# The fifth matmul of a query block, on half of the array's rows and in pairs

## The edit

The fifth matmul of a block (`w1` with the low part of the 64 query rows) has a product only in 64 of its 128 rows that matters: the high part of the weights. It now takes only 64 rows. It is moved behind the sixteen other matmuls of a pair of banks: a rope block takes rows 0 to 63 of `w1`, and a folded block takes rows 64 to 127 of a new array `w1_up` with the high part there. Both banks of a pair are signalled behind these four. `start` is set for the first block of a bank alone and `stop` for the last. To make room in memory, the two `kv` buffers share one allocation, `squares` is gone and its values go to `wa_raw`, and `hi_tmp` is half as large; the gain of `kv` is loaded twice.

```diff
@@ -75,10 +75,11 @@
 
         q0 = [sb(f"q0{i}", [P, QC]) for i in range(2)]
         q1 = [sb(f"q1{i}", [P, QC]) for i in range(2)]
-        kv = [sb(f"kv{i}", [KVR, KC]) for i in range(2)]
+        kv_both = sb("kv", [P, KC])
+        kv = [kv_both[KVR * i:KVR * (i + 1), :] for i in range(2)]
         wo = [sb(f"wo{i}", [P, 4, D]) for i in range(2)]
         head_t = [sb(f"head_t{i}", [P, 384]) for i in range(2)]
-        hi_tmp = sb("hi_tmp", [P, 2, 256], F32R)
+        hi_tmp = sb("hi_tmp", [P, 256], F32R)
         gains = sb("gains", [P, 3])
         gscale = sb("gscale", [P, 2])
 
...
@@ -294,8 +295,9 @@
                 c = h * (ND + VD)
                 pe.transpose(tp[:, 0:128], q0[gp][:, h * QK:h * QK + ND], ident[:, :])
                 pe.transpose(tp[:, 128:256], q1[gp][:, h * QK:h * QK + ND], ident[:, :])
-                pe.transpose(tp[:, 256:320], kv[gp][:, c:c + ND], ident[0:64, 0:64])
-                pe.transpose(tp[:, 320:384], kv[gp][:, c + ND:c + ND + VD], ident[0:64, 0:64]).then_inc(turned, 1)
+                one = ident[KVR * gp:KVR * (gp + 1), KVR * gp:KVR * (gp + 1)]
+                pe.transpose(tp[:, 256:320], kv[gp][:, c:c + ND], one)
+                pe.transpose(tp[:, 320:384], kv[gp][:, c + ND:c + ND + VD], one).then_inc(turned, 1)
 
             def fold(n, j):
                 i = STEPS * n + j
...
@@ -392,7 +394,8 @@
                 fv = fold_ps[:, :, :, :].rearrange("p a h r -> p a (h r)")
                 nc.scalar.activation(w["w0_hi"][:, bass.ds(FOLD + g * 256, 256)], fv[:, 0, :], ACT.Copy)
                 nc.scalar.activation(w["w1"][0:64, bass.ds(FOLD + g * 256, 256)], fv[0:64, 1, :], ACT.Copy)
-                nc.scalar.activation(hi_tmp[64:128, 1, :], fv[64:128, 1, :], ACT.Copy).then_inc(nope_hi, 1)
+                nc.scalar.activation(w["w1_up"][64:128, bass.ds(g * 256, 256)], fv[64:128, 1, :], ACT.Copy)\
+                    .then_inc(nope_hi, 1)
 
             def split_out(m):
                 act.wait_ge(folded, m + 1)
...
@@ -408,7 +411,7 @@
 
                 act.wait_ge(projected, 2 * i + tl + 1)
                 for k, (c, m) in enumerate([(0, QR), (QR, KVR)]):
-                    nc.scalar.activation(squares[:, tl, c:c + m], a_ps[tl][:, c:c + m], ACT.Square,
+                    nc.scalar.activation(wa_raw[:, tl, c:c + m], a_ps[tl][:, c:c + m], ACT.Square,
                                          accum_out=sumsq[:, tl, k:k + 1]).then_inc(squares_done, 1)
 
             def roots(i):
...
@@ -501,7 +504,8 @@
                 fv = fold_ps[:, :, :, :].rearrange("p a h r -> p a (h r)")
                 cols = bass.ds(FOLD + g * 256, 256)
                 lo(w["w0_lo"][:, cols], fv[:, 0, :], w["w0_hi"][:, cols])
-                lo(w["w1"][64:128, cols], fv[64:128, 1, :], hi_tmp[64:128, 1, :]).then_inc(nope_done, 1)
+                lo(w["w1"][64:128, cols], fv[64:128, 1, :], w["w1_up"][64:128, bass.ds(g * 256, 256)])\
+                    .then_inc(nope_done, 1)
 
             def out_low(m):
                 dve.wait_ge(out_hi, m + 1)
...
@@ -731,6 +735,11 @@
 
         @block.tensor
         def _(pe):
+            def block_of(hf, k, m):
+
+                col = (4 * hf + k // 2) * 256 + m * P if k % 2 == 0 else 2048 + (8 * hf + k // 2 * 2 + m) * P
+                return slice(col, col + P)
+
             def queries(c, hf, first):
 
                 u = 2 * c + hf
@@ -747,18 +756,21 @@
                     else:
                         pe.wait_ge(nope_copied, 4 * u + g - 1)
                     for m in range(2):
-                        if k % 2 == 0:
-                            col = (4 * hf + g) * 256 + m * P
-                        else:
-                            col = 2048 + (8 * hf + 2 * g + m) * P
                         out = banks[k % 4][:, m, :]
-                        cols = slice(col, col + P)
-                        pe.matmul(out, w["w0_hi"][:, cols], q_split[:, 0, :], start=True, stop=False)
+                        cols = block_of(hf, k, m)
+                        pe.matmul(out, w["w0_hi"][:, cols], q_split[:, 0, :], start=(m == 0), stop=False)
                         pe.matmul(out, w["w0_lo"][:, cols], q_split[:, 0, :], start=False, stop=False)
                         pe.matmul(out, w["w0_hi"][:, cols], q_split[:, 1, :], start=False, stop=False)
                         pe.matmul(out, w["w1"][:, cols], q_split[:, 2, :], start=False, stop=False)
-                        mm = pe.matmul(out, w["w1"][:, cols], q_split[:, 3, :], start=False, stop=True)
-                    mm.then_inc(q_bank, 1)
+                    if k % 2 == 1:
+                        for m in range(2):
+                            rope_cols, nope_col = block_of(hf, k - 1, m), (8 * hf + 2 * g + m) * P
+                            lower = pe.matmul(banks[(k - 1) % 4][:, m, :], w["w1"][0:64, rope_cols],
+                                              q_split[0:64, 3, :], start=False, stop=(m == 1))
+                            upper = pe.matmul(banks[k % 4][:, m, :], w["w1_up"][64:128, nope_col:nope_col + P],
+                                              q_split[64:128, 3, :], start=False, stop=(m == 1))
+                        lower.then_inc(q_bank, 1)
+                        upper.then_inc(q_bank, 1)
 
             def scores(c, hf, first):
 
...
@@ -1442,6 +1454,7 @@
             sb = lambda name, shape, dt=F32R: ctx.enter_context(nc.sbuf_tensor(name, shape, dt))
             w = {
                 "w0_hi": sb("w0_hi", [P, 4096]), "w0_lo": sb("w0_lo", [P, 4096]), "w1": sb("w1", [P, 4096]),
+                "w1_up": sb("w1_up", [P, 2048]),
                 "n_hi": sb("n_hi", [P, NH // 2, D]), "n_lo": sb("n_lo", [P, NH // 2, D]),
                 "z_stored": ctx.enter_context(nc.semaphore("z_stored")),
             }
```

More of the change, by code:

```diff
@@ L95, in prepare @@
         z = sb("z", [P, 2, QA])
-        squares = sb("squares", [P, 2, QR + KVR])
         sumsq = sb("sumsq", [P, 2, 2])
@@ L173, in group @@
                         .then_inc(group_in[gp], 16)
-                sp.dma_start(kv[gp][:, :], w_kvb[:, bass.ds(g * KC, KC)]).then_inc(group_in[gp], 16)
+                sp.dma_start(kv[gp], w_kvb[:, bass.ds(g * KC, KC)]).then_inc(group_in[gp], 16)
             def output_rows(g, gp):
@@ L218, in _ @@
             sp.dma_start(gains[64:128, 1:2], g_qa[P:QR, :]).then_inc(gains_in, 16)
-            sp.dma_start(gains[0:64, 2:3], g_kva).then_inc(gains_in, 16)
+            for half in range(2):
+                sp.dma_start(gains[64 * half:64 * half + 64, 2:3], g_kva).then_inc(gains_in, 16)
             group(0, 0)
@@ L371, in rope_high @@
                     last = nc.scalar.activation(
-                        hi_tmp[64:128, 0, x * P:(x + 1) * P].rearrange("r (h f) -> r h f", h=4),
+                        hi_tmp[64:128, x * P:(x + 1) * P].rearrange("r (h f) -> r h f", h=4),
                         qv[64:128, :, ND + x * HR:ND + (x + 1) * HR], ACT.Copy)
@@ L465, in _ @@
         def _(dve):
-            dve.wait_ge(gains_in, 64)
+            dve.wait_ge(gains_in, 80)
             nc.vector.tensor_scalar(gscale[:, :], gains[:, 0:2], QK ** -0.5, None, ALU.mult).then_inc(gs_done, 1)
@@ L479, in scale_group @@
                 nc.vector.tensor_scalar(q1[gp][:, :], q1[gp][:, :], gscale[:, 1:2], None, ALU.mult).then_inc(qkv_scaled, 1)
-                nc.vector.tensor_scalar(kv[gp][:, :], kv[gp][:, :], gains[0:64, 2:3], None, ALU.mult)\
+                nc.vector.tensor_scalar(kv[gp], kv[gp], gains[KVR * gp:KVR * (gp + 1), 2:3], None, ALU.mult)\
                     .then_inc(qkv_scaled, 1)
@@ L495, in rope_lo @@
                               qv[64:128, :, ND + x * HR:ND + (x + 1) * HR],
-                              hi_tmp[64:128, 0, x * P:(x + 1) * P].rearrange("r (h f) -> r h f", h=4))
+                              hi_tmp[64:128, x * P:(x + 1) * P].rearrange("r (h f) -> r h f", h=4))
                 last.then_inc(rope_done, 1)
```

## The computation

```python
q_c = rmsnorm(hidden_states @ w_qa, g_qa)              # 192 latent features
q = (q_c @ w_qb).reshape(b, s, NH, QK).transpose(0, 2, 1, 3)   # 32 heads, 128 + 64
q_nope, q_rope = (q[..., :ND], q[..., ND:])
k_c = rmsnorm(k_c, g_kva)                              # 64 latent features
kst = (k_c @ w_kvb).reshape(b, s, NH, ND + VD).transpose(0, 2, 1, 3)
k_nope, v = (kst[..., :ND], kst[..., ND:])
...
q_rope = q_rope * cos + rotate_half(q_rope) * sin
scores = jnp.einsum('bhqd,bhkd->bhqk', query, key_s) * scaling
attn = jax.nn.softmax(scores, axis=-1)
out = jnp.einsum('bhqk,bhkd->bhqd', attn, v)
```

## Where the time went without the edit

| what | value |
|---|---|
| median of 3 runs | 1255.67 us |
| span of the profiled execution | 1253.6 us |
| TensorE busy | 1190.0 us (95%) |
| VectorE busy | 688.2 us (55%) |
| ScalarE busy | 444.6 us (35%) |
| GpSimd busy | 237.7 us (19%) |
| each of the five query matmul lines, 512 times | 145.3 to 145.8 us, 284 to 285 ns of one |
| `heads<-rot` transfers, 256 of 128 KB | 2.5 us from issue to landing |
| granted TensorE clock, 190 to 1060 us (attention) | 0.99 |

### Its profile

How to read it: one execution, slowest core, us unless ns; L and a number is a source line. 1 busy time by engine, 2 the same in 40 slices (tenths; PEclk the granted TensorE clock), 3 DMA queues, 4 the chain that set the end, 5 groups by cost and what they waited for, 6 DMA issues and landing times. The chain is left out here.

```text
span 1253.6 us, 24809 instructions
## 1 busy us (share of the span) xinstructions
PE 1190.0 (95%) x8128; PEld 962.7 (77%) x8128; DVE 688.2 (55%) x1077; ACT 444.6 (35%) x930; POOL 237.7 (19%) x401
## 2 busy tenths in 40 slices
PE   6999965999999999999999999999999995799998
PEld 5888845778888788887888877888878873577776
DVE  2555524565666666566655656656666566423333
ACT  4778733332332323333233323333233222122221
POOL 2121102111221112221112211122111212022220
PEclk9999968999999999999999999999999997889999
DMA  7776522322213232132321232212232125135443
GB/s 202 226 206 208 175 59 52 86 49 82 75 44 100 53 86 75 44 89 64 86 75 44 78 74 82 79 44 75 67 87 74 46 78 153 37 101 146 145 128 116
DMA packets 102598, 118.80 MB, mean 95 GB/s; under 512 B 23323, under 2 KB 71970, under 8 KB 102438
## 3 DMA queue, kind: packets, MB, share of 16 engines
q1 hardware_dynamic: 93030, 101.78, 29.7%
q10 hardware_dynamic: 9536, 16.65, 4.6%
HBM read 60.71 MB, written 24.12 MB: 68 GB/s over the span
## 5 line engine op out<-in xcount | busy, mean ns | idle before, releaser
L897 POOL TENSOR_TENSOR rot<-rot_a,rot_b 128x512 f32<-128x512 f32 x128 | 165.8, 1296 | 668.3 <-DVE rot_b L925 668.3
L806 PE MATMUL o_ps<-n_hi,c_hi 128*128 128x512 f32 x512 | 205.4, 401 | 0.0
L808 PE MATMUL o_ps<-n_hi,c_lo 128*128 128x512 f32 x512 | 201.9, 394 | 0.0
L807 PE MATMUL o_ps<-n_lo,c_hi 128*128 128x512 f32 x512 | 201.9, 394 | 0.0
L925 DVE TENSOR_TENSOR rot_a<-bank,tab 128x512 f32<-128x512 f32 x128 | 88.5, 691 | 197.9 <-PE bank L760 197.9
L756 PE MATMUL bank<-q_split,w_hi 128*128 128x256 f32 x512 | 145.8, 285 | 9.3 <-DVE q_split L913 9.3
L849 ACT ACTIVATE heads<-bank 64x512 f32<-64x512 f32 x128 | 75.8, 592 | 209.1 <-PE bank L760 209.1
L859 ACT ACTIVATE c_hi<-bank 128x512 fp32r<-128x512 f32 x128 | 76.5, 597 | 200.7 <-PE bank L793 200.7
L757 PE MATMUL bank<-q_split,w_lo 128*128 128x256 f32 x512 | 145.4, 284 | 0.0
L758 PE MATMUL bank<-q_split,w_hi 128*128 128x256 f32 x512 | 145.3, 284 | 0.0
L759 PE MATMUL bank<-q_split,w 128*128 128x256 f32 x512 | 145.3, 284 | 0.0
(11 more groups left out here) (147 smaller groups left out, 1949.7 us busy)
## 6 DMA issues: line engine op xcount, KB each, us to landing
heads<-rot SPq DMA_DIRECT2D x256, 128.0 KB, 2.5
x_in<-in_x SPq DMA_DIRECT2D x16, 512.0 KB, 6.0
wo<-in_L_attn_w_o SPq DMA_DIRECT2D x8, 1024.0 KB, 5.6
x_res<-in_x SPq DMA_DIRECT2D x16, 512.0 KB, 4.3
s_x<-x_out SPq DMA_DIRECT2D x16, 512.0 KB, 3.2
out<-y ACTq DMA_DIRECT2D x32, 256.0 KB, 3.3
x<-s_x ACTq DMA_DIRECT2D x28, 256.0 KB, 3.1
b_rows<-s_lora_bf SPq DMA_DIRECT2D x100, 32.0 KB, 2.0
```

Of the source, the lines that this page charges most:

```text
L806: pe.matmul(o_ps[:, tl, :], c_hi[:, j, toks], w["n_hi"][:, n, :], start=(n == 0), stop=False)
L807: pe.matmul(o_ps[:, tl, :], c_hi[:, j, toks], w["n_lo"][:, n, :], start=False, stop=False)
L808: mm = pe.matmul(o_ps[:, tl, :], c_lo[:, j, toks], w["n_hi"][:, n, :], start=False, stop=(n == 15))
L897: nc.gpsimd.tensor_tensor(rot[:, :, g, :], rot_a[g % 2][:, :, :], rot_b[g % 2][:, :, :], ALU.add).then_inc(rope_added, 1)
```

## Expected

TensorE was taken to bound the attention. Per half chunk, -0.24 us of queries and +0.7 us of waiting scores gave +0.46 us, times 32 = +15 us, shaded to +11 us: 1267 us, range 1248 to 1288.

## Timing with the edit

New time over old: 1.0339, so slower.

The kernel takes 1298.02 us in the median (1296.94 to 1298.95, 4 runs) against 1256.07 us before: ratio 1.0339, 95% interval 1.0318 to 1.0359. That is 42 us slower, and outside the forecast's range.

A forecast was written before the change was run, and what follows sets the result against it.

The forecast's parts named there:

- Late release: End of a half chunk's queries: both banks signalled 1.2 us later against 0.4 us slack; scores wait 0.8 us, about 0.7 net.
- Pairs side by side: Query matmuls: two half-row pairs running side by side take 0.24 us instead of 0.48, removing 0.24 us per pair of banks.
- The cost of changing the tiling: Queries, each pair of banks: 0.08 us extra into half rows and 0.10 us out, leaving some 0.06 us gain.
- The sum: Attention, per half chunk: -0.24 + 0.7 = +0.46 us, times 32 = +15 us, shaded towards cheaper switches to +11 us.
- Reuse of the banks inside the queries and the preparation: Banks are reused 2.2 us or more after release, enough for two 0.69 us rope operations; the preparation should not move.

## Review

### Why the prediction was wrong

The main cause of the outcome: the change made the kernel 42 us slower (1256.07 to 1298.02 us) by two costs. The larger one is the late signal of the last rope bank of each half chunk (a half chunk is 256 tokens and 16 heads, and there are 32). With the fifth matmuls on all 128 rows but in their new place the kernel took 1280.7 us against 1254.22 us for the kernel before beside it, 26.5 us. The other is the change of the array's tiling, into half rows and back, 128 visits in all, each with two half-row pairs (two matmuls on 64 rows each, one for either bank): with the half rows on top of that it is 1298.02 us, 17.3 us more. The forecast had the first at 22 us and the second as a gain of 8 us; the first was foreseen, the second is where it failed.

- **Late release: right, its size a little small.** The forecast was that both banks of the last pair of a half chunk are signalled at the end of the queries, 1.2 us later, that the chain through VectorE, GpSimd and eight transfers had 0.4 us of slack, and that the scores wait about 0.7 to 0.8 us. From the first output matmul behind the queries to the scores it took 9.27 us before and 10.07 us after, 0.80 us more. With the last pair of banks of each half chunk put back to its old order and signals, the wait in front of the scores vanished but for the first, and the kernel took 1269.23 us. The 26.5 us are 0.83 us for each half chunk; in the profile of that kernel the queries take 9.59 us as before, and the stretch to the scores 10.03 us and not 9.27. What was not seen beforehand is that 0.2 us of this delay show at the weighing already (it starts 5.89 us behind the first output matmul and not 5.66), probably since VectorE's softmax stands behind the last rope; that does not add, because the scores wait for the transfers anyway.
- **Pairs side by side: right, but not by its evidence.** The forecast was that a half-row pair costs 0.12 us, as one full matmul does, because the column tiles of the weighing run two at a time. But there 32 records take 3.67 us, some 0.22 us for a pair, which is what two full matmuls cost: these records show no gain, and no row had shown that half rows do better: that was luck. The two halves start within 0.01 us of each other, and with 512 columns in each half in place of 256 the step from pair to pair grew from 0.23 to 0.34 us, by one half's columns (0.11 us) and not by two. A visit with one pair took 0.74 us where a visit with two took 0.87 us, so a pair adds 0.13 us. The Trainium skill, page "TensorE: Matmul & The Clock Gate", section "Part 3: Packing small matmuls — row/col tiling", has matmuls in distinct row groups run at the same time; by that rule, the trace agrees.
- **The cost of changing the tiling: the step that failed.** The prediction took 0.08 us for going in and 0.10 us for coming out, 0.18 us for a visit against 0.24 us saved. Each of these is only one half of one switch. As the timeline reads, a switch has two parts: the engine starts the first matmul of the new tiling 0.09 us late, and its weight load, which otherwise hides under the matmul ahead of it, stands open for 0.11 us and makes that first matmul's step longer. The prediction took its prices from the switches between full rows and column tiles around the weighing and the scores. At the entry it read the late start and not the longer first step, which lies inside a merged row of 32 matmuls (the first two of them last 0.43 us, the others 0.38, so 0.05 us more); at the exit it read the longer step behind the first output matmul and not the late start (the last scores matmuls start at 622.42 and the output at 622.73, 0.31 us apart where the steps of the scores are 0.22). With both parts these very records give some 0.34 us, more than the 0.24 saved. The weight loads show both at once: in one tiling they are 0.11 to 0.12 us apart, across a switch 0.32 us, 0.20 us extra, in and out alike. With a second visit for each pair of banks and the same matmuls the kernel took 1343.77 us, 45.8 us more for 128 visits, 0.36 us each. So going in and out costs some 0.38 us against the 0.24 saved: a visit loses 0.14 to 0.15 us where the prediction had it win 0.06. The page "TensorEngine Tiling (Array Packing)" of the Trainium skill, section "Key Properties", says that changing the tiling mode drains the engine; the trace agrees in that the engine starts 0.09 us late each time, but the ends of matmuls are modelled, so it does not show when the array is empty.
- **The sum.** Per half chunk the prediction had -0.24 + 0.7 = +0.46 us. Measured in the medians of 30 half chunks of the profiled executions: the queries went from 9.59 to 10.05 us (+0.46) and the stretch from there to the scores from 9.27 to 10.05 us (+0.78), together +1.24 us, times 32 = 40 us of the 42. Of the missing 0.78 us per half chunk, 0.70 are the switches (+0.46 for -0.24) and 0.08 the late release, together 25 us. Shading the sum by 4 us towards cheaper switches moved it further away.
- **Reuse of the banks inside the queries and the preparation: right.** Each pair of banks after the first takes the same 2.54 us, which is the visit's 0.14 us over 2.40 us and no wait, and the attention's first query starts at 181.9 us after and at 181.3 us before. Over all six profiled executions it starts between 178.4 and 182.2 us, so a difference of a few us between two single executions says nothing.

### What to carry to other kernels

A packed tiling is paid at its edges: put the cost of going in and coming out (here 0.2 us each, both the late start and the open weight load) against what one visit saves, and gather much work in one visit. Two half-row pairs are too few here, since they save 0.24 us; at 0.12 us saved for a pair, a visit would need more than three (an estimate from these numbers, not run). Before several results are signalled together to group such work, follow the chain behind the earliest of them: here 1.1 us of measured delay met some 0.3 us of slack, and that cost more than the tiling did net (26.5 against 17.3 us).

### What was not expected of the hardware

A switch of tiling cost 0.20 us in the weight loads' spacing (0.32 us against 0.12) both when going to half rows and when coming back, and the entry was the same 0.21 us in front of pairs with 256 and with 512 columns. A pair of half-row matmuls reads as 0.38 us long when it is the first of a visit and 0.28 us when it is the second, so the busy time of the two lines (64.3 us each) says little of what they cost. TensorE's granted clock was 0.971 over the span before and after, and 0.99 in the attention both times, so the clock has no part in the difference.
